# Masking of attention scores split between VectorE, ScalarE and GpSimd

## What was changed

The blanking products and their two constant tiles go. `MASKED_BY_DVE = 1`: VectorE masks bank 0 alone, ScalarE copies banks 1 to 3 as they are, and GpSimd masks the copies in SBUF, with three selections of 2 x 128 columns and one product of 3 x 98 columns for each batch. The attention of a batch waits for GpSimd's four results in place of ScalarE's one; the next scores wait for VectorE's mask and ScalarE's copy. GpSimd's `add_beta(1)` moves behind `multiply_sums(3)`.

```diff
-            nc.gpsimd.tensor_scalar(ident16[:], P("center"), 1.0 / D, None, ALU.add).then_inc(neg_mask_ready, 1)
-            pool.wait_ge(masks_ready, 3)
-            nc.gpsimd.tensor_scalar(neg_mask[:], mask_all[:], -1.0, MASKED, ALU.add, ALU.mult)\
-                .then_inc(neg_mask_ready, 1)
...
+            def mask_copies(b):
+
+                pool.wait_ge(copied, b + 1)
+                pair = s_all[b % 2][:, MASKED_BY_DVE:PAIRS, :]
+                low = pair[:, :, 0:2 * SEQ].rearrange("p j (r l) -> p j r l", r=2)[:, :, :, 0:LO]
+                for j in range(PAIRS - MASKED_BY_DVE):
+                    nc.gpsimd.affine_select(low[:, j], low[:, j], [[0, 2], [1, LO]], ALU.is_ge, 0.0, base=0,
+                                            channel_multiplier=-1).then_inc(late_masked, 1)
+                nc.gpsimd.tensor_tensor(pair[:, :, HIGH_AT:PAIR_COLS], pair[:, :, HIGH_AT:PAIR_COLS],
+                                        mask_all[:, HIGH_AT:PAIR_COLS].unsqueeze(1)
+                                        .to_broadcast([128, PAIRS - MASKED_BY_DVE, 2 * HI]),
+                                        ALU.mult).then_inc(late_masked, 1)
+
             pool.wait_ge(decay_ready, 2)
+            pool.wait_ge(masks_ready, 3)
             multiply_sums(0)
+            mask_copies(0)
             multiply_sums(1)
+            mask_copies(1)
             decay_keys(TEXT_B)
+            mask_copies(2)
             add_beta(0)
+            mask_copies(3)
             multiply_sums(2)
+            mask_copies(4)
+            mask_copies(5)
+            multiply_sums(3)
             add_beta(1)
-            multiply_sums(3)
+            mask_copies(6)
+            mask_copies(7)
...
-                act.wait_ge(relu_scores_done, b + 1)
-                nc.scalar.activation(s_all[b % 2][:, 2:4, :], score_banks(1), ACT.Relu).then_inc(rectified, 1)
+                act.wait_ge(copy_scores_done, b + 1)
+                nc.scalar.activation(s_all[b % 2][:, MASKED_BY_DVE:PAIRS, :], score_banks(MASKED_BY_DVE, PAIRS), ACT.Identity).then_inc(copied, 1)
...
-                dve.tensor_tensor(s_all[b % 2][:, 0:2, :], score_banks(0),
-                                  mask_all[:].unsqueeze(1).to_broadcast([128, 2, PAIR_COLS]),
+                dve.tensor_tensor(s_all[b % 2][:, 0:MASKED_BY_DVE, :], score_banks(0, MASKED_BY_DVE),
+                                  mask_all[:].unsqueeze(1).to_broadcast([128, MASKED_BY_DVE, PAIR_COLS]),
                                   ALU.mult).then_inc(masked, 1)
...
-            def blank(b):
-
-                if b == 0:
-                    pe.wait_ge(neg_mask_ready, 2)
-                    pe.wait_ge(tok_in_h, 2)
-                else:
-                    pe.wait_ge(rectified, b)
-                for j in range(2, 4):
-                    mm(bank(j, PAIR_COLS), ident16[:], neg_mask[:], start=True, stop=False)
...
                 pe.wait_ge(masked, b + 1)
-                pe.wait_ge(rectified, b + 1)
+                pe.wait_ge(late_masked, 4 * b + 4)
```

More of the change, by code:

```diff
@@ L44 @@
 PAIR_COLS = 2 * SEQ + 2 * HI
-MASKED = 3.0e38
 UNITS = BATCH * TOP
@@ L111, in build @@
         mask_all = sb("mask_all", [128, PAIR_COLS])
-        neg_mask = sb("neg_mask", [128, PAIR_COLS], BF16)
-        ident16 = sb("ident16", [128, 128], BF16)
         bias_v2 = sb("bias_v2", [128, 2 * D])
@@ L182, in build, with score_banks @@
         HIGH_AT = 2 * SEQ
+        MASKED_BY_DVE = 1
         def row_group(j):
             return slice(ROW * j, ROW * j + ROW)
-        def score_banks(n):
-            two = ps[:, 2 * n * BANK:(2 * n + 2) * BANK].rearrange("p (k c) -> p k c", k=2)
-            return two[:, :, 0:PAIR_COLS]
+        def score_banks(first, end):
+            some = ps[:, first * BANK:end * BANK].rearrange("p (k c) -> p k c", k=end - first)
+            return some[:, :, 0:PAIR_COLS]
         OUT_BANKS = (AV, VALUE)
@@ L249, in build @@
         bias_v_ready = sem("bias_v_ready")
-        neg_mask_ready = sem("neg_mask_ready")
+        late_masked = sem("late_masked")
         pair_decay_ready = sem("pair_decay_ready")
@@ L322, in build @@
         mask_scores_done = sem("mask_scores_done")
-        relu_scores_done = sem("relu_scores_done")
+        copy_scores_done = sem("copy_scores_done")
         masked = sem("masked")
-        rectified = sem("rectified")
+        copied = sem("copied")
         att_ready = sem("att_ready")
@@ L512, in _, with copy_late @@
             rstd_of_set(TEXT_B)
-            def rectify(b):
-                act.wait_ge(relu_scores_done, b + 1)
-                nc.scalar.activation(s_all[b % 2][:, 2:4, :], score_banks(1), ACT.Relu).then_inc(rectified, 1)
+            def copy_late(b):
+                act.wait_ge(copy_scores_done, b + 1)
+                nc.scalar.activation(s_all[b % 2][:, MASKED_BY_DVE:PAIRS, :], score_banks(MASKED_BY_DVE, PAIRS), ACT.Identity).then_inc(copied, 1)
             def den_reciprocal(g):
@@ L575, in exp_gate @@
                                      accum_out=gl[:, g, 1, 1:2]).then_inc(gate_exp_ready, 1)
-            rectify(0)
+            copy_late(0)
             square_of_set(IMG_B)
@@ L582, in _ @@
             k_parts(TEXT_B)
-            rectify(1)
+            copy_late(1)
             den_reciprocal(0)
@@ L586, in _ @@
             k_parts(IMG_B)
-            rectify(2)
+            copy_late(2)
             den_reciprocal(1)
-            rectify(3)
+            copy_late(3)
             square_out(0)
             rstd_out(0)
-            rectify(4)
+            copy_late(4)
             den_reciprocal(2)
@@ L595, in _ @@
             rstd_h1(0)
-            rectify(5)
+            copy_late(5)
             square_out(1)
@@ L599, in _ @@
             rstd_out(1)
-            rectify(6)
+            copy_late(6)
             den_reciprocal(3)
@@ L604, in _ @@
             exp_gate(0)
-            rectify(7)
+            copy_late(7)
             square_out(2)
@@ L1197, in scores @@
                     pe.wait_ge(k_dec_ready[IMG_A + b // 4], 1)
-                if b >= 1:
+                if b == 0:
+                    pe.wait_ge(tok_in_h, 2)
+                else:
                     pe.wait_ge(masked, b)
+                    pe.wait_ge(copied, b)
                 for j in range(PAIRS):
                     mm(bank(j, 2 * SEQ), k_dec[row_group(j), at:at + LO], q_pair[row_group(j), :, at:at + SEQ],
-                       start=(j < 2), stop=(j < 2))
+                       start=True, stop=True)
                 for j in range(PAIRS):
                     high = mm(bank(j, 2 * HI, at=HIGH_AT), k_dec[row_group(j), at + HI:at + SEQ],
-                              q_pair[row_group(j), :, at + LO:at + SEQ], start=(j < 2), stop=True)
-                    if j == 1:
+                              q_pair[row_group(j), :, at + LO:at + SEQ], start=True, stop=True)
+                    if j == MASKED_BY_DVE - 1:
                         high.then_inc(mask_scores_done, 1)
-                high.then_inc(relu_scores_done, 1)
+                high.then_inc(copy_scores_done, 1)
             def attend(b):
@@ L1278, in spread_gates @@
                 if g == 0:
-                    pe.wait_ge(rectified, BATCH)
+                    pe.wait_ge(copied, BATCH)
                 elif g == 1:
@@ L1299, in _ @@
             tok_project(1)
-            blank(0)
             scores(0)
@@ L1307, in _ @@
             values(1)
-            blank(1)
             scores(1)
@@ L1315, in _ @@
             values(2)
-            blank(2)
             scores(2)
@@ L1321, in _ @@
             values(3)
-            blank(3)
             scores(3)
@@ L1328, in _ @@
             variance_out(0)
-            blank(4)
             scores(4)
@@ L1336, in _ @@
             variance_h1(0)
-            blank(5)
             scores(5)
@@ L1344, in _ @@
             variance_out(1)
-            blank(6)
             scores(6)
@@ L1353, in _ @@
             gates(0)
-            blank(7)
             scores(7)
```

## The program it belongs to

```python
q = (elu(q) + 1) / sqrt(E);  k = elu(k) + 1
k_d = k * lam ** (-idx);     q_d = q * lam ** idx
mem = cumsum(einsum('blhe,blhf->blhef', k_d, v), axis=1)
num = einsum('blhe,blhef->blhf', q_d, mem)
den = einsum('blhe,blhe->blh', q_d, cumsum(k_d, axis=1)) + 1e-6
out = (num / den) @ W_out + b_out      # then a layernorm and a residual
```

## Baseline

| what | value |
|---|---|
| time, median of 3 runs | 130.42 us (130.19 to 131.11) |
| profiled execution, its own time | 129.92 us |
| its span in the trace | 128.1 us |
| TensorE products busy | 110.8 us, 86% of the span |
| VectorE busy | 74.9 us, 58% |
| ScalarE busy | 77.0 us, 60% |
| GpSimd busy | 17.2 us, 13% |
| VectorE's mask of two banks (L812) | 8 times, 1086 ns each |
| ScalarE's Relu of two banks (L517) | 8 times, 924 ns each |
| GpSimd's decay of keys (L381) | once, 1189 ns |

### Its profile

One profiled execution on the slowest core, in us unless ns is written; L12 is line 12 of the kernel. 1 busy time (PEld: TensorE's weight loads), 2 busy tenths in 40 slices (PEclk: granted clock), 3 DMA queues, 4 the chain that ended last, 5 costly groups with the idle time before them and its releaser, 6 DMA issues.

```text
span 128.1 us, 2544 instructions
## 1 busy us (share of the span) xinstructions
PE 110.8 (86%) x858; PEld 85.5 (67%) x858; DVE 74.9 (58%) x226; ACT 77.0 (60%) x185; POOL 17.2 (13%) x20
## 2 busy tenths in 40 slices
PE   6977998769999798898996997963996899999990
PEld 6963865515676465564564684943995799999990
DVE  5023368958389956767487688360856654543321
ACT  3003669573996347548475499849562477677651
POOL 2005100002024562200000410005041000000000
PEclk9999999999999999999999999997799999999999
DMA  4996999000000000000000000000000010000000
GB/s 88 408 397 160 350 401 494 0 0 5 5 0 5 0 0 5 0 0 0 0 5 0 5 0 3 0 0 0 0 28 19 9 33 3 28 28 0 28 28 28
DMA packets 3082, 8.21 MB, mean 64 GB/s; under 512 B 256, under 2 KB 2304, under 8 KB 2944
## 3 DMA queue, kind: packets, MB, share of 16 engines
q1 hardware_dynamic: 1872, 6.96, 14.4%
q10 hardware_dynamic: 1200, 1.13, 2.6%
HBM read 7.36 MB, written 0.72 MB: 63 GB/s over the span
## 4 chain that ended last, share of the span: by engine, by line
PE 62%; DVE 20%; ACT 10%; issue 5%; DVEq 2%
PE ps L1059 62%; DVE q_pair L745 3%; DVE q_seq L831 2%; DVE q_exp L827 2%; DVE w_slots L988 1%; DVEq L987 1%; DVE k_seq L752 1%; ACT qk_sum L558 1%; ACT L623 1%; ACT sq L536 1%; ACT hid_slots L569 1%; ACT rstd L539 1%; DVE s_all L812 1%; DVE k_sum L836 1%; ACT sq L423 1%
## 5 line engine op out<-in xcount | busy, mean ns | idle before, releaser
L1059 PE MATMUL ps<-hid_slots,w_slots 128*128 128x177 f32 x128 | 23.2, 327 | 3.0 <-ACT hid_slots L569 2.6
L569 ACT ACTIVATE hid_slots<-ps,w_slots 128x177 f32<-128x177 f32 x64 | 20.8, 410 | 5.5 <-PE ps L1059 5.1
L1059 PEld LDWEIGHTS ps<-hid_slots,w_slots 128*128 128x128 f32 x128 | 20.9, 198 | 3.5 <-ACT hid_slots L569 2.7
L1059 PE MATMUL ps<-k_sum,w_slots 128*128 128x177 f32 (+1 forms) x128 | 22.3, 318 | 0.0
L1059 PEld LDWEIGHTS ps<-k_sum,w_slots 128*128 128x128 f32 x128 | 20.0, 192 | 0.8 <-DVE w_slots L988 0.4
L988 DVE COPY w_slots<-expert_w 128x1029 f32 x16 | 11.2, 698 | 10.5 <-DVE rden L1000 4.2
L633 ACT ACTIVATE eo_slots<-ps,w_slots 128x177 f32<-128x177 f32 x16 | 6.6, 414 | 8.3 <-PE ps L1059 7.0
L517 ACT ACTIVATE s_all<-ps 128x904 f32<-128x904 f32 x8 | 7.4, 924 | 6.0 <-PE ps L1059 6.0
L1059 PE MATMUL ps<-sq,prm 128*128 128x354 f32 (+2 forms) x24 | 9.4, 475 | 1.0 <-ACT qk_sum L558 0.6
L409 POOL TENSOR_TENSOR gl<-euler,gl 2x8 f32<-2x8 f32 x3 | 5.0, 1676 | 37.4 <-DVE gl L909 37.4
L1059 PEld LDWEIGHTS ps<-s_all,v_all 128*32 128x32 f32 x256 | 6.1, 109 | 4.1 <-issue 3.0
(11 more groups left out here) (131 smaller groups left out, 173.4 us busy)
## 6 DMA issues: line engine op xcount, KB each, us to landing
expert_w<-experts SPq DMA_DIRECT2D x1, 4116.0 KB, 12.2
out<-rden SPq DMA_DIRECT2D x8, 88.5 KB, 1.7
prm<-params SPq DMA_DIRECT2D x1, 645.0 KB, 8.6
patch_in<-patches ACTq DMA_DIRECT2D x1, 588.0 KB, 5.4
patch_in<-patches SPq DMA_DIRECT2D x1, 588.0 KB, 7.2
h<-text ACTq DMA_DIRECT2D x2, 256.0 KB, 9.9
patch_w<-w_patch SPq DMA_DIRECT2D x1, 384.0 KB, 5.2
prm<-params SPq DMA_DIRECT2D x1, 351.5 KB, 6.0
```

Source lines behind the costliest of these rows:

```text
L569: nc.scalar.activation(hid[k % 2][:, c, :], bank(2 * (k % 2) + c // 2, SEQ, at=(c % 2) * SEQ), ACT.Gelu, bias=w_fix[k][:, B1_AT + c:B1_AT ...
L1059: return nc.tensor.matmul(*args, **kw)
```

## On the chip

Run time went up by 1.3%.

| | before | after |
|---|---|---|
| median of the first comparison (4 executions each) | 130.31 us (130.15 to 131.11) | 131.75 us (131.08 to 132.62) |
| repeated, 12 executions each, same chip | 130.62 us (130.06 to 131.04) | 131.19 us (130.49 to 132.80) |
| mean of the 12 | 130.58 us | 131.40 us |
| profiled execution: time, span | 129.92, 128.1 us | 131.34, 129.1 us |

The ratio of the first comparison is 1.0134, with a 95% interval of 1.0069 to 1.0199: there the changed kernel was slower by 1.3%.

The account below looks back on a forecast made before the run. Between 29 and 70 us the chain of waits was taken to alternate between TensorE and short stretches of ScalarE and VectorE. Sum: 130.42 - 2.0 (removed work) + 1.0 (GpSimd's queue) = 129.4 us, range 128.3 to 131.6.

Parts of the forecast that it names:

- a gain of 2.0 us: Between 29 and 70 us: about 1.5 us from removed blanking products plus 0.5 us from VectorE's halved masking.
- Sixteen bf16 products; three pairs on the chain give 1.5 us.: Removed blanking pairs, about 0.49 us each: two within 9.00 us from 28.93, one within 1.69 us from 63.31; others bring nothing.
- The pair at 63 us: Last blanking pair, at 63.44 us in TensorE's 1.69 us piece from 63.31; its removal was counted as gain, about 0.49 us.
- the second pair: Second of two blanking pairs inside the 9.00 us that TensorE alone carries from 28.93; about 0.49 us counted as gain.
- VectorE's mask is half as long: 0.5 us on the chain.: VectorE masks half as many columns; one such 1.01 us piece is on the chain, giving 0.5 us.
- ScalarE's longer copy falls into idle time.: ScalarE's copy of the scores grows by an estimated 0.45 us, mostly into idle time.
- A mask on GpSimd takes 2.0 to 2.8 us, and its order of work hands 1 us back.: GpSimd, in order from about 40 us, delays the product for denominator group 2; about 1 us of gain is handed back.
- near 48: With 2.3 us per mask, GpSimd's product for denominator group 2, needed by TensorE at 48.04 less the gain, ends near 48 us.

## Review

### Why the prediction was wrong

It said 129.4 us: a gain of 2.0 us, of which GpSimd hands 1.0 back. Measured were 131.75 us against 130.31 in four executions each, and a mean of 131.40 against 130.58 us in twelve. The step that failed is the gain. Out of 2.0 us came 0.52 us, and GpSimd's masks took 0.46 to 0.69 us of the attention stage, so that the stage (from the last addition to the tokens to the experts' second layer) became 0.17 us longer in place of 1.0 us shorter: 50.77 against 50.60 us in executions whose granted clock does not fall in it. That is 1.17 of the 2.0 us between the forecast and the mean of twelve. The loss itself comes in the main from two costs that the prediction did not have; the main cause is the first, 0.4 us of the 0.8 us by which the means of twelve differ (the span is the time from the first to the last instruction in the trace, the mean clock the granted clock of TensorE over an execution, 1 being full speed):

- In every execution of the changed kernel some 0.4 us more lie outside the span: 2.16 to 2.28 us, against 1.78 to 1.88. The traces show a load of 8 KB of instructions there, 1.0 us behind the end of the span, which the kernel before doesn't have. With 64 idle fills on GpSimd early in the program that load moved to 17 us, into the kernel, and 1.68 to 1.75 us were left outside the span.
- In part of the executions TensorE's clock falls to half behind a wait that the change lengthened, from 0.68 to 1.51 us, ahead of the first out projection; the removal of the blanking products alone makes it 1.45 us. No profile of the changed kernel itself caught the fall; those of two variants with nearly the same wait (1.45 us with copies in place of selections, 1.53 us with the 64 fills) did, right behind it, and it costs 1.3 us (52.06 against 50.77 us for the stage). Of 16 executions of the changed kernel 5 reached 132 us, all five with spans of 129.9 us or more at a mean clock of 0.974. With three idle products in that wait none of 12 had such a span; if the chance were the same for both, all five would fall on the 16 about once in 22 times. Of 102 executions of the kernel before 9 had, but at a mean clock of 0.970 or 0.971; the one trace near that clock (0.968) shows a longer fall behind the stage. So it is argued, from the variants' traces and from the filled wait, and not seen that the five are falls behind this wait. Two of the five were among the first four: with 1.3 us taken off these two (132.17 and 132.62 us), the median of the four would be 131.2 us.

Executions at a mean clock of 0.98 or more differ by 0.55 us (130.92 us in 9, 130.37 us in 58), which is the 0.17 us of the stage and the 0.4 us at the end. Over all executions, 16 and 102, the means differ by 0.76 us: the clock adds 0.2 us on average, since the kernel before loses time by its clock too. The 1.44 us of the first four hold 0.55 us of the clock (131.75 - 131.2), 0.4 and 0.17 us as above, and some 0.3 us that the longer series doesn't show; warm-up products at the start, which differ by up to 1.4 us between the profiles of all these kernels, could make that, which is not shown.

The steps of the prediction one by one:

- "Sixteen bf16 products; three pairs on the chain give 1.5 us." This failed first. With the products alone taken out, the stage got 0.52 us shorter and the kernel's median 0.53 us, and the first pair alone brought 0.48 us of that (the first scores stand 0.56 us after the tokens' last addition in place of 1.04). The chain of waits names the engine that came last; it doesn't say by how little the next one was ahead. The pair at 63 us lay in a piece of pure TensorE work, yet VectorE's normalization, on which the product after it depends, was ready only then too: with the pair gone TensorE waited 0.53 us for it. At the second pair the same happened (a wait of 0.29 us for VectorE's values in the changed kernel).
- "VectorE's mask is half as long: 0.5 us on the chain." The mask did shrink, from 1.09 to 0.62 us, but the piece behind it grew from 0.56 to 1.02 us: before and after it ends 0.22 us behind GpSimd's decay of keys. This is so even with GpSimd's masks taken out (1.03 us). The term is zero.
- "ScalarE's longer copy falls into idle time." This held as far as the runs show, and the size was about right (0.45 us estimated, 1300 - 924 = 376 ns measured). The first copy stands on the chain at 30.73 us, but with no blanking products and no mask on GpSimd the centering of group 0 stands 20.34 us after the tokens' last addition in both kernels, the one in which VectorE masks two banks and ScalarE copies two and the one in which VectorE masks one and ScalarE copies three. The 0.23 us that the second loses behind that come from GpSimd's second addition, which the change moved and which ran beside a small piece of VectorE there (0.68 us in place of 0.29).
- "A mask on GpSimd takes 2.0 to 2.8 us, and its order of work hands 1 us back." The mechanism was right: a mask took 1.9 to 2.6 us, and the denominators waited 1.20 us for GpSimd, at the place named. The time of that wait was not: the terms of its queue add to 8.8 us from about 40 us, which is 48.8 us and not the "near 48" of the prediction unless the queue starts earlier, and it did not (11.86 us after the tokens' last addition, 11.82 before); the product ended at 49.42 us. GpSimd's masks cost 0.46 us in the stage by taking them out, 0.69 us against the kernel without blanking products. By the traces about half came from VectorE, slowed to 1.77 in place of 1.22 us at the pairs of queries, and half from the queue: against the kernel without GpSimd's masks the out projection of group 0 stands 0.40 us later after the tokens' last addition, and the centering behind the denominators 0.79 us. No run separates the two.

The Trainium skill, "GPSIMD Engine Reference", section "Specifications", says that GpSimd's SBUF interfaces are shared with VectorE, with contention for instructions of VectorE in a 2-port mode or with two SBUF inputs. The trace agrees: pieces with two SBUF inputs went from 0.56 to 1.02 us and from 1.22 to 1.77 us beside GpSimd's products, while the masks with an input in PSUM stayed at 0.60 to 0.62 us.

The Trainium skill, "Runtime: NRT & Kernel Launch", section "Instruction fetch mechanics", says that crossing a block boundary of the instruction stream is mostly hidden, with blocks of 16 KiB. Here loads of 8 KB are seen beside those of 16 KB, and with the one at the end of the program went 0.4 us outside the span; where page and measurement differ, the measurement decides.

What stays open: one of the 12 executions with the wait filled still had a mean clock of 0.974 (131.79 us), and its trace was not taken, so it isn't known where its clock fell. Nor is it shown why the kernel with 64 fills had the fall in 8 of 10 executions and the changed kernel in 5 of 16: the wait is 1.5 us in both, but they ran on different chips. And the load of instructions 0.60 us behind the end, in the kernel before with 32 fills, cost only 0.05 us, so how a load at the end makes 0.4 us is open.

### What to carry to other kernels

Price a removal by the time at which the next engine is ready, not by the piece of the chain that it lies in: three pairs of 0.49 us "on the chain" were worth 0.52 us together, nearly all of it from the first. Before work goes to GpSimd, look at which VectorE pieces with two SBUF inputs will run beside it, and count its queue as one chain. After a change, compare time minus span and the granted clock of many executions with those before, and quiet executions with quiet ones: here a longer wait of TensorE went with more falls of its clock, and four executions don't show how often.

### What was not expected of the hardware

- Right behind a wait of TensorE of 1.45 to 1.53 us the granted clock went to 0.50 for about 3.4 us in the traces of two kernels (43.5 to 46.9 us, 44.0 to 47.4 us); in both profiles of the changed kernel, with a wait of 1.51 us, it did not.
- Two pieces of VectorE with two inputs in SBUF, which met a product of GpSimd, ended at the same time behind it wherever they had started: 0.54 to 0.55 us for the one of 512 columns and 0.21 to 0.22 us for the one of 196, in the kernel before, the changed one and those without blanking products and without GpSimd's masks.
- The length of an engine's program can show at the very end: in the changed kernel 64 fills of one column on GpSimd, 1.88 us of its idle time, took 0.4 us or more off the time outside the span.
- A selection of 256 columns on GpSimd takes about as long as a copy of them (452 and 446 ns as means of 24 each beside VectorE's work).
